# Window attention before a routed feed-forward: wider score tiles, spare matmuls and a shorter loop on TensorE

## The chip, the cores and the metric

One core of a Trainium2 chip runs the whole program. Its engines are TensorE (matrix products, PE in the profile, with PEld for its weight loads), VectorE (DVE), ScalarE (ACT), GpSimd (POOL) and SyncE (SP, which issues transfers). The metric is the device time of one launch in microseconds (us), lower is better.

## The reference, cut to what matters

The input is 4 images of 48 x 48 positions with 64 channels. The first half is window attention with 8 heads of 8 channels over windows of 64 positions, the second a mixture of 8 experts of which each token uses two.

```python
qkv = x.reshape(Bs * H * W, C) @ W_qkv + b_qkv          # x is layer-normed; 9216 tokens
q = _rope2(q); k = _rope2(k)                             # rotary over (8, 8)
attn = jnp.einsum('bhnd,bhmd->bhnm', q * SCALE, k)       # 144 windows, 8 heads, 64 x 64
attn = softmax(attn + mask)                              # only a third of the windows are masked
out = jnp.einsum('bhnm,bhmd->bhnd', attn, v) @ W_proj + b_proj
x = x + roll(out)
t = x; h = silu(t' @ w1[e]) * (t' @ w3[e]); y = h @ w2[e]   # t' = layernorm(t), top 2 of 8 experts
out = t + sum of gate * y over a token's two experts
```

## The kernel before

A tile is 128 tokens, that is two windows. The attention stage works on groups of G = 4 tiles, 18 groups in all. Every engine runs the same loop over groups and each has its own hand-written order of work inside the body. Engines meet at counting semaphores: `after(eng, s, t, back)` makes an engine wait until semaphore `s` shows that tile `t` is done. `groups` writes five bodies out one by one, then runs two hardware loops with two bodies in an iteration (the second with the attention mask), then writes five bodies out again (three for the drain of the pipeline beyond the last group). In the body for tile number b, several groups are in flight: the layer norm, the transposition and the q, k, v products belong to group b, the scores and the softmax to group b - G (`att_g`), the output projection to b - 2G (`out_g`), the router to b - 3G (`route`) and the places in the experts' lists to b - 4G (`send`).

TensorE's body has these blocks in this order, and each begins with its waits:

- `scores(att_g, 0)`: the products of q and k for tiles 0 and 1. Rows of `q_st` and `k_bd` hold 16 channels for each head (8 and a rotated twin), so 32 rows of the array hold two heads; `k_bd` holds k twice, each time with every other head set to zero, so that one product of 32 rows gives the scores of two heads (128 columns). The first half of the heads (rows 0 to 63 of the array) is done here, the second half in `scores_rest`, which waits for the first and comes after a `turn_probs`. In the last third of the groups a product with the mask (L381, 512 columns of bf16) comes first, into each of two banks.
- `turn_probs(t, jt)`: four transposes of the probabilities of one tile (L408), waits for ScalarE's exponential (`s_exp`) and for the copy of the previous tile's (`s_ptc`).
- the transposes of the normed input (L444), and `weigh_values` (L420): probabilities times v of one tile.
- the same again for tiles 2 and 3, and further `turn_probs` and `weigh_values`, with the transposes of the attention output (L470), of the second norm's output (L481), the projection (L490), the router (L497), and the products for q and k (L506, L507) between them.
- L517: the sum of k with its rotated twin, which needs VectorE's rotations of k and q (L873); then the v products (L521).

ScalarE's body: the masked copy of v into `v_bd` (L642, two copies, one for each window of a tile), the copy of turned probabilities `keep_turned` (L626), the copy of the transposed input (L650), `exponent` (L631), the second norm (L619), small copies, `k_bd` from the sum (L678, two copies of 128x512), the exponential of tile 3, the first norm of the next group (L609) and the rows to be sent (L688). `v_bd` has two buffers, which alternate between groups (`par`). VectorE's `soften` finds the maxima of a tile's scores (L863) and subtracts them (L866).

GpSimd sends each tile's rows to lists in memory, one for each expert, with eight indirect transfers for each group (L1083). When all groups are sent, the expert stage begins: 51 blocks of 384 rows go through the experts' weights (L555 to L579), and their results are added to the output by indirect transfers (L1133). The change leaves this stage as it is.

## Time and profile before

| | us |
|---|---|
| median of 3 runs | 725.24 |
| the 3 runs | 716.59, 725.24, 734.67 |
| the profiled execution, whole | 730.67 |
| the profiled execution, first to last instruction | 728.7 |
| PE busy, DVE busy, ACT busy, POOL busy | 621.5, 490.3, 392.6, 446.3 |
| attention stage on TensorE, from its first transposes to its last count | 13.0 to 337.6 |
| expert stage | from about 361 to the end |

The profiled execution took 1.9 us more than its span. Times in the rows below count from the first instruction. A row of the timeline merges instructions of one kind (`x16` is 16 instructions), and gives the start, the time from the first start to the last end, and in brackets how long the engine stood idle before them and what ended that. An fp32 matmul of this kernel shows as two instructions. As matmuls overlap, the time that a block takes from the others is the distance from its start to the start of the next block.

### The profile page before, as it was taken

The numbers are of one execution on the slowest core, as the hardware profiler recorded it, in microseconds if no ns is written. First come the engines' busy times: TensorE is split into PE (matmuls) and PEld (weight loads), VectorE is DVE, ScalarE is ACT, GpSimd is POOL, SyncE is SP. The second block draws the span as 40 slices with busy tenths as digits, with TensorE's granted clock in tenths as the row PEclk, the third lists the DMA queues.
The fourth block names the chain that finished last, engine by engine and source line by source line (L and its number), as shares of the span: only waits on it lengthen the run. The fifth ranks groups of instructions, "written<-read, shape, count | busy, mean of one in ns | idle before, by whom it ended". The sixth has DMA issues, their size and how long they took to land.

```text
span 728.7 us, 21437 instructions
## 1 busy us (share of the span) xinstructions
PE 621.5 (85%) x5937; PEld 389.8 (53%) x5937; DVE 490.3 (67%) x1662; ACT 392.6 (54%) x898; POOL 446.3 (61%) x416
## 2 busy tenths in 40 slices
PE   1999898889999999951099999999899999999992
PEld 0566676666666666640055555555555555545551
DVE  3467868787767878863066767767677776767672
ACT  1376757665656776632055655555555555645551
POOL 1011666767564677567736766666676766766766
PEclk9999969996968999965589999999999999999996
DMA  9500000100000000011323444343343434434442
GB/s 339 218 9 9 24 25 23 33 24 26 20 24 21 26 26 26 24 35 37 65 40 39 46 47 44 41 47 45 38 49 39 46 46 39 47 46 41 46 47 15
DMA packets 84055, 34.29 MB, mean 47 GB/s; under 512 B 80430, under 2 KB 80942, under 8 KB 83502
## 3 DMA queue, kind: packets, MB, share of 16 engines
q0 software_dynamic: 27504, 10.10, 14.6%
q1 hardware_dynamic: 56510, 23.68, 12.9%
q8 instruction: 21, 0.34, 0.2%
q14 instruction: 20, 0.16, 0.1%
HBM read 20.21 MB, written 13.34 MB: 46 GB/s over the span
## 4 chain that ended last, share of the span: by engine, by line
PE 29%; issue 9%; DMA 9%; POOL 7%; DVE 2%; POOLq 1%; ACT 1%; DVEq 1%; SPq 0%; ACTq 0%
PE bank L555 14%; DMA out<-y_out,token 8%; PE bank L569 7%; POOL out L1133 4%; POOL expert_rows L1083 3%; PE bank L537 2%; PE bank L560 1%; PE bank L556 1%; ACT gate_h L714 1%; DVE y_out L1034 1%; PE bank L420 1%; PE bank L579 1%; POOLq L1143 0%; PE bank L408 0%; PE bank L490 0%
## 5 line engine op out<-in xcount | busy, mean ns | idle before, releaser
L1133 POOL DMA_INDIRECT out<-y_out,token x159 | 246.8, 1552 | 120.0 <-DVE y_out L1034 63.0
L555 PE MATMUL bank<-xs,w_sb 64*128 64x384 f32 x510 | 182.2, 498 | 14.3 <-DVE y_out L1034 11.8
L556 PE MATMUL bank<-xs,w_sb 64*128 64x384 f32 x510 | 182.8, 499 | 0.0
L1083 POOL DMA_INDIRECT expert_rows<-rows,slot_u x144 | 141.7, 984 | 53.5 <-issue 36.8
L1052 DVE TENSOR_TENSOR hid<-gate_h,bank 128x384 f32<-128x384 f32 x255 | 140.3, 553 | 37.3 <-ACT gate_h L712 20.7
L712 ACT ACTIVATE gate_h<-bank 128x384 f32<-128x384 f32 x255 | 125.1, 491 | 68.6 <-PE bank L556 68.5
L555 PEld LDWEIGHTS bank<-xs,w_sb 64*128 64x128 f32 x510 | 91.0, 188 | 98.7 <-issue 55.1
L569 PE MATMUL bank<-hid,w_sb 128*64 128x384 f32 x612 | 110.0, 495 | 0.0
L556 PEld LDWEIGHTS bank<-xs,w_sb 64*128 64x128 f32 x510 | 91.0, 188 | 0.0
L626 ACT ACTIVATE pt<-bank 128x512 f32<-128x512 f32 x72 | 42.8, 595 | 60.1 <-PE bank L408 59.8
L1032 DVE COPY token<-meta 128x2 uint16 x156 | 30.3, 194 | 64.4 <-DMA out<-y_out,token 63.0
L721 ACT ACTIVATE y_odd<-bank 64x384 f32<-64x384 f32 x51 | 24.8, 487 | 85.8 <-PE bank L569 85.8
L863 DVE TENSOR_REDUCE smax<-bank 128x8 f32<-128x512 f32 x72 | 49.1, 682 | 24.7 <-PE bank L392 24.7
L420 PEld LDWEIGHTS bank<-v_bd,pt 128*64 128x64 f32 x1152 | 44.4, 151 | 38.5 <-issue 37.3
L569 PEld LDWEIGHTS bank<-hid,w_sb 128*64 128x64 f32 x612 | 40.6, 135 | 43.8 <-issue 37.9
L420 PE MATMUL bank<-v_bd,pt 128*64 128x18 f32 x1152 | 51.2, 223 | 10.9 <-ACT pt L626 10.8
L1078 POOL TENSOR_TENSOR ln_rstd<-ln_vare,minus_half 128x4 f32<-128x4 f32 x36 | 38.0, 1055 | 27.8 <-issue 14.1
L408 PE MATMUL bank<-consts,probs 128*128 128x128 f32 x288 | 52.1, 309 | 2.7 <-issue 1.3
L392 PE MATMUL bank<-k_bd,q_st 32*64 32x128 f32 x1152 | 50.8, 293 | 1.4 <-issue 1.2
L866 DVE TENSOR_TENSOR probs<-bank,smax 128x512 f32<-128x512 f32 x72 | 49.8, 691 | 3.0
L537 PE MATMUL bank<-consts,xin 128*128 128x128 f32 x156 | 28.8, 294 | 25.3 <-DMA xin<-expert_rows 25.3
L631 ACT ACTIVATE probs<-probs 128x512 f32<-128x512 f32 x72 | 45.0, 626 | 4.5 <-DVE probs L866 4.0
(124 smaller groups left out, 981.9 us busy)
## 6 DMA issues: line engine op xcount, KB each, us to landing
xin<-expert_rows SPq DMA_DIRECT2D x51, 99.0 KB
xin<-expert_rows SPq DMA_DIRECT2D x51, 96.0 KB
w_sb<-w SPq DMA_DIRECT2D x1, 3072.0 KB, 22.8
out<-y_out,token POOLq DMA_INDIRECT x159, 3.1
out<-res_all SPq DMA_DIRECT2D x18, 128.0 KB, 2.0
expert_rows<-rows,slot_u POOLq DMA_INDIRECT x144
x_all<-x_win SPq DMA_DIRECT2D x1, 1664.0 KB, 9.4
res_all<-x_res SPq DMA_DIRECT2D x1, 1664.0 KB, 12.9
```

The costliest lines, as they stand in the source:

```text
L392: mm = pe.matmul(ps[2 * pair_no + x][w * N:(w + 1) * N, at:at + P], q_st[heads, toks], k_bd[heads, :, toks], start=fresh, stop=fresh or (p ...
L408: mm = pe.transpose(ps_pt[:, pr * P:(pr + 1) * P], probs[:, jt % 2, 2 * pr:2 * pr + 2, :], ident)
L420: mm = pe.matmul(ps_pv[w * N:(w + 1) * N, jt * 72 + pr * 18:jt * 72 + (pr + 1) * 18], pt[:, jt % 2, pr % 2 * 2 + pr // 2, w * N:(w + 1) * ...
L555: pe.matmul(ps_h[c % RING], w13_sb[0:C, e, c, :], xs[0:C, :], start=True, stop=True)
L556: pe.matmul(ps_g[c % RING], w13_sb[C:2 * C, e, c, :], xs[C:2 * C, :], start=True, stop=True).then_inc(s_h, 1)
L569: mm = pe.matmul(ps_y[half * C:(half + 1) * C, :], w2_sb[:, e, c, :], hid[:, c, :], start=(c < 2), stop=(c >= CHUNKS - 2))
L712: mm = act.activation(gate_h[:, c % RING, :], ps_h[c % RING], ACT.Silu)
L863: dve.reduce_max(top_s, sc, AX).then_inc(s_max, 1)
L866: dve.tensor_tensor(probs[:, jt % 2, :, :].rearrange("p (x h) k -> p x h k", x=2), sc, top_s.unsqueeze(3).to_broadcast([P, 2, HEADS // 2, ...
L1052: mm = dve.tensor_tensor(hid[:, c, :], gate_h[:, c % RING, :], ps_g[c % RING], ALU.mult)
L1083: pool.indirect_dma_start(rows_dram, bass.IndirectOffsetOnAxis(ap=slot_u[:, spar, i // 2, i % 2:i % 2 + 1], axis=0), rows[:, spar, i // 2, ...
L1133: pool.indirect_dma_start(out, bass.IndirectOffsetOnAxis(ap=token[:, c:c + 1], axis=0), y_out[:, c, :], None, compute_op=ALU.add).then_inc ...
```

## The change

- The scores: a product now takes 64 rows of the array, with four heads, and gives 256 columns. `k_bd` holds k four times, each time with one head in four kept, so ScalarE makes four copies of 128x512 where it made two. Both halves of the heads are done in one block; `scores_rest` and its semaphore are gone. The probabilities' transposes come in the plain order of heads.
- Spare matmuls: `turn_probs` issues products of the identity with the broadcast mask (bf16, 128 rows, 512 columns) into the bank that the transposes will overwrite, after the wait for `s_ptc` and ahead of the wait for `s_exp`: four before the turns of tiles 3 and 0, two before those of tiles 1 and 2, twelve in a group. The first two bodies have none.
- TensorE's hardware loops have one body in an iteration.
- `v_bd` has one buffer. ScalarE's masked copies of v move from the head of the body to behind `exponent(att_g, 0)`, and wait for all products with the previous group's v.

```diff
--- before.py
+++ after.py
@@ -138,8 +138,8 @@
         xt = sb("xt", [P, GT])
         q_st = sb("q_st", [P, GT])
         k_st = sb("k_st", [P, GT])
-        k_bd = sb("k_bd", [P, 2, GT])
-        v_bd = sb("v_bd", [P, 2, G, 2, 4, 18])
+        k_bd = sb("k_bd", [P, 4, GT])
+        v_bd = sb("v_bd", [P, G, 2, 4, 18])
         smax = sb("smax", [P, 2, HEADS])
         probs = sb("probs", [P, 2, HEADS, N])
         pt = sb("pt", [P, 2, 4, P])
@@ -263,7 +263,7 @@
 
         block = ctx.enter_context(nc.Block())
 
-        def groups(eng, body):
+        def groups(eng, body, by_pairs=True):
 
 
             def ok(t):
@@ -272,9 +272,13 @@
                 body(g * G, ok, False, g % 2)
             for lo, hi, masked in ((FILL_GROUPS, LAST_UNMASKED + 1, False), (LAST_UNMASKED + 1, GROUPS - 1, True)):
                 assert (hi - lo) % 2 == 0
-                with eng.Fori(lo * G, hi * G, 2 * G) as b:
-                    body(b, ok, masked, lo % 2)
-                    body(b + G, ok, masked, (lo + 1) % 2)
+                if by_pairs:
+                    with eng.Fori(lo * G, hi * G, 2 * G) as b:
+                        body(b, ok, masked, lo % 2)
+                        body(b + G, ok, masked, (lo + 1) % 2)
+                else:
+                    with eng.Fori(lo * G, hi * G, G) as b:
+                        body(b, ok, masked, 0)
             for g in range(GROUPS - 1, GROUPS + DRAIN_GROUPS):
                 body(g * G, ok, True, g % 2)
 
@@ -379,36 +383,30 @@
                 if masked:
                     for x in range(2):
                         pe.matmul(ps[2 * pair_no + x], ident_b, mask_b.unsqueeze(1).to_broadcast([P, HEADS, N]), start=True, stop=False)
-                head_rows(pair_no, 0, not masked).then_inc(s_rows0, 2)
-
-            def head_rows(pair_no, part, fresh):
-
                 for k in range(2):
                     for x in range(2):
-                        heads = slice((2 * part + x) * 32, (2 * part + x + 1) * 32)
+                        heads = slice(x * C, (x + 1) * C)
                         for w in range(2):
                             toks = slice((2 * pair_no + k) * P + w * N, (2 * pair_no + k) * P + (w + 1) * N)
-                            at = (2 * k + part) * P
-                            mm = pe.matmul(ps[2 * pair_no + x][w * N:(w + 1) * N, at:at + P],
-                                           q_st[heads, toks], k_bd[heads, :, toks], start=fresh, stop=fresh or (part, k) == (1, 1))
-                return mm
-
-            def scores_rest(tg, pair_no, masked):
-
-                after(pe, s_rows0, tg + 2 * pair_no, -1)
-                hold(pe)
-                head_rows(pair_no, 1, not masked).then_inc(s_score, 2)
-
-            def turn_probs(t, jt):
+                            mm = pe.matmul(ps[2 * pair_no + x][w * N:(w + 1) * N, k * 2 * P:(k + 1) * 2 * P],
+                                           q_st[heads, toks], k_bd[heads, :, toks], start=not masked, stop=not masked or k == 1)
+                mm.then_inc(s_score, 2)
+
+            def turn_probs(t, jt, spare=0):
 
                 after(pe, s_ptc, t, 1)
+                if spare:
+                    hold(pe)
+                    for _ in range(spare):
+
+                        pe.matmul(ps_pt, ident_b, mask_b.unsqueeze(1).to_broadcast([P, HEADS, N]), start=True, stop=True)
                 after(pe, s_exp, t, 0)
                 hold(pe)
                 for pr in range(4):
                     mm = pe.transpose(ps_pt[:, pr * P:(pr + 1) * P], probs[:, jt % 2, 2 * pr:2 * pr + 2, :], ident)
                 mm.then_inc(s_pt, 1)
 
-            def weigh_values(t, jt, vpar):
+            def weigh_values(t, jt):
 
                 after(pe, s_ptc, t, 0)
                 after(pe, s_vbd, t - jt, -(G - 1))
@@ -418,8 +416,8 @@
                 for pr in range(4):
                     for w in range(2):
                         mm = pe.matmul(ps_pv[w * N:(w + 1) * N, jt * 72 + pr * 18:jt * 72 + (pr + 1) * 18],
-                                       pt[:, jt % 2, pr % 2 * 2 + pr // 2, w * N:(w + 1) * N],
-                                       v_bd[:, vpar, jt, w, pr, :], start=True, stop=True)
+                                       pt[:, jt % 2, pr, w * N:(w + 1) * N],
+                                       v_bd[:, jt, w, pr, :], start=True, stop=True)
                 mm.then_inc(s_pv, 1)
 
             def body(b, ok, masked, par):
@@ -427,15 +425,14 @@
                 if isinstance(b, int) and b == G:
                     pe.wait_ge(wr_in, 32)
                     pe.matmul(ps_bias, wqkv_sb[0:C, W_VBIAS:W_VBIAS + 1], wproj_sb[0:C, :], start=True, stop=True).then_inc(s_bias, 1)
+                early = isinstance(b, int) and b < LAG_PROJ
                 if isinstance(b, int) and b == LAG_PROJ:
                     pe.wait_ge(cb_in, 48)
 
                 if ok(att_g):
                     scores(att_g, 0, masked)
                 if ok(b - LAG_PT):
-                    turn_probs(b - LAG_PT, 3)
-                if ok(att_g):
-                    scores_rest(att_g, 0, masked)
+                    turn_probs(b - LAG_PT, 3, 0 if early else 4)
                 if ok(b):
                     after(pe, s1xn, b, -(G - 1))
                     after(pe, s_kbd, b - G, -(G - 1))
@@ -444,14 +441,13 @@
                         mm = pe.transpose(ps_xt[:, g * P:(g + 1) * P], xn[:, g, :, :], ident)
                     mm.then_inc(s_xt, G)
                 if ok(b - LAG_PV):
-                    weigh_values(b - LAG_PV, 3, par)
+                    weigh_values(b - LAG_PV, 3)
 
                 if ok(att_g):
                     if isinstance(b, int) and b == G:
                         pe.wait_ge(s_biased, 1)
                     scores(att_g, 1, masked)
-                    turn_probs(att_g, 0)
-                    scores_rest(att_g, 1, masked)
+                    turn_probs(att_g, 0, 0 if early else 4)
                 if ok(send):
                     after(pe, s_members, send, -(G - 1))
                     pe.wait_ge(s_counted, send + G)
@@ -470,7 +466,7 @@
                         mm = pe.transpose(ps_ot[:, g * P:(g + 1) * P], att[:, g, :], ident)
                     mm.then_inc(s_ot, G)
                 if ok(att_g):
-                    weigh_values(att_g, 0, 1 - par)
+                    weigh_values(att_g, 0)
 
                 if ok(route):
                     after(pe, s2xn, route, -(G - 1))
@@ -481,7 +477,7 @@
                         mm = pe.transpose(ps_xn2t[:, m * P:(m + 1) * P], xn2[:, 2 * m:2 * m + 2, :], ident)
                     mm.then_inc(s_x2t, G)
                 if ok(att_g):
-                    turn_probs(att_g + 1, 1)
+                    turn_probs(att_g + 1, 1, 0 if early else 2)
                 if ok(out_g):
                     after(pe, s_otc, out_g, -(G - 1))
                     after(pe, s_sub, att_g + 1, 0)
@@ -506,10 +502,10 @@
                     pe.matmul(ps_q, wqkv_sb[0:C, W_QK:W_QK + P], xt[0:C, :], start=True, stop=True)
                     pe.matmul(ps_k, wqkv_sb[C:2 * C, W_QK:W_QK + P], xt[C:2 * C, :], start=True, stop=True).then_inc(s_qk, G)
                 if ok(att_g):
-                    weigh_values(att_g + 1, 1, 1 - par)
-
-                if ok(att_g):
-                    turn_probs(att_g + 2, 2)
+                    weigh_values(att_g + 1, 1)
+
+                if ok(att_g):
+                    turn_probs(att_g + 2, 2, 0 if early else 2)
                 if ok(b):
                     after(pe, s_kst, b, -(G - 1))
                     after(pe, s_qst, b, -(G - 1))
@@ -521,8 +517,8 @@
                             mm = pe.matmul(ps_v[own, w * C:(w + 1) * C], xt[own, w * N:(w + 1) * N], wqkv_sb[own, W_V:W_V + C], start=True, stop=True)
                     mm.then_inc(s_v, G)
                 if ok(att_g):
-                    weigh_values(att_g + 2, 2, 1 - par)
-            groups(pe, body)
+                    weigh_values(att_g + 2, 2)
+            groups(pe, body, by_pairs=False)
 
             pe.wait_ge(s_counted, TILES + G)
             after(pe, s_place, TILES - 1, 0)
@@ -634,14 +630,6 @@
 
             def body(b, ok, masked, par):
                 att_g, out_g, route, send = b - G, b - 2 * G, b - 3 * G, b - 4 * G
-                if ok(att_g):
-                    after(act, s_v, att_g, -(G - 1))
-                    after(act, s_pv, att_g - 2 * G, -(G - 1))
-                    v = ps_v.rearrange("p (x d) -> p x d", d=2 * HD)
-                    for h in range(2):
-                        mm = act.activation(v_bd[:, 1 - par, :, :, :, h * HD:(h + 1) * HD].rearrange("p g w a d -> p (g w a) d"),
-                                            v[:, :, h * HD:(h + 1) * HD], ACT.Copy, scale=v_mask[:, h:h + 1])
-                    mm.then_inc(s_vbd, G)
                 if ok(b - LAG_PT):
                     keep_turned(b - LAG_PT, 3)
                 if ok(b):
@@ -650,6 +638,13 @@
                     act.activation(xt[:], ps_xt, ACT.Copy).then_inc(s_xtc, G)
                 if ok(att_g):
                     exponent(att_g, 0)
+                    after(act, s_v, att_g, -(G - 1))
+                    after(act, s_pv, att_g - G, -(G - 1))
+                    v = ps_v.rearrange("p (x d) -> p x d", d=2 * HD)
+                    for h in range(2):
+                        mm = act.activation(v_bd[:, :, :, :, h * HD:(h + 1) * HD].rearrange("p g w a d -> p (g w a) d"),
+                                            v[:, :, h * HD:(h + 1) * HD], ACT.Copy, scale=v_mask[:, h:h + 1])
+                    mm.then_inc(s_vbd, G)
                     keep_turned(att_g, 0)
                 if ok(route):
                     normalize2(route)
@@ -674,8 +669,8 @@
                 if ok(b):
                     after(act, s_sum, b, -(G - 1))
                     after(act, s_score, b - G, -(G - 1))
-                    for k in range(2):
-                        mm = act.activation(k_bd[:, k, :], ps_sum, ACT.Copy, scale=parity[:, k:k + 1])
+                    for k in range(4):
+                        mm = act.activation(k_bd[:, k, :], ps_sum, ACT.Copy, scale=head_mask[:, k:k + 1])
                     mm.then_inc(s_kbd, G)
                 if ok(att_g):
                     exponent(att_g + 3, 3)
@@ -880,10 +875,9 @@
             ln1_average(0)
             dve.wait_ge(c_in, 16)
             dve.wait_ge(w_in, 16)
-            for k in range(2):
-                for w in range(2):
-                    for g in range(G):
-                        mm = dve.tensor_copy(v_bd[:, k, g, w, :, 16:18], v_mask.unsqueeze(1).to_broadcast([P, 4, 2]))
+            for w in range(2):
+                for g in range(G):
+                    mm = dve.tensor_copy(v_bd[:, g, w, :, 16:18], v_mask.unsqueeze(1).to_broadcast([P, 4, 2]))
             mm.then_inc(init_s, 1)
             ln1_center_squares(0)
             ln1_squares(0)
```

## Rows read from the trace of the kernel before

**Rows 1.** Windows: each engine's busy time, granted TensorE clock, DMA share, in three stretches.

```profile
core 0: us, PE busy (x) PEld busy (x) DVE busy (x) ACT busy (x) POOL busy (x), PEclk, DMA share, GB/s
...
204.20:221.20 17.00, 17.00 (x144) 11.99 (x142) 11.29 (x46) 7.21 (x17) 11.71 (x15) 0.51 0.09 26
...
45.00:222.00 177.00, 162.44 (x2171) 116.07 (x2168) 136.00 (x505) 111.72 (x278) 104.14 (x131) 0.86 0.08 23
222.00:313.00 91.00, 84.12 (x1220) 57.87 (x1220) 72.35 (x271) 60.51 (x151) 55.60 (x73) 0.98 0.09 26
```

**Rows 2.** Timeline of TensorE, the sum of k and twin (L517), once a group.

```profile
79.98 1.10 PE L517 MATMUL bank<-k_st,consts 128*128 128x512 f32 x2 [0.79 <-DVE q_st L873]
...
115.00 1.10 PE L517 MATMUL bank<-k_st,consts 128*128 128x512 f32 x2 [0.78 <-DVE q_st L873]
...
130.58 1.10 PE L517 MATMUL bank<-k_st,consts 128*128 128x512 f32 x2 [0.79 <-DVE q_st L873]
...
217.21 2.04 PE L517 MATMUL bank<-k_st,consts 128*128 128x512 f32 x2
...
282.87 1.10 PE L517 MATMUL bank<-k_st,consts 128*128 128x512 f32 x2 [0.78 <-DVE q_st L873]
...
298.64 1.10 PE L517 MATMUL bank<-k_st,consts 128*128 128x512 f32 x2 [0.78 <-DVE q_st L873]
```

**Rows 3.** Timeline of TensorE in the unmasked group from 116.02 to 130.58 us.

```profile
116.02 1.15 PE L521 MATMUL bank<-wqkv_sb,xt 64*64 64x64 f32 x32
...
118.10 0.67 PE L392 MATMUL bank<-k_bd,q_st 32*64 32x128 f32 x16 [0.35 <-issue]
118.69 0.66 PE L408 MATMUL bank<-consts,probs 128*128 128x128 f32 x4
119.28 0.67 PE L392 MATMUL bank<-k_bd,q_st 32*64 32x128 f32 x16
119.88 0.66 PE L444 MATMUL bank<-consts,xn 128*128 128x128 f32 x4
121.16 0.65 PE L420 MATMUL bank<-v_bd,pt 128*64 128x18 f32 x16 [0.62 <-ACT pt L626]
...
124.19 0.65 PE L420 MATMUL bank<-v_bd,pt 128*64 128x18 f32 x16
125.08 0.41 PE L481 MATMUL bank<-consts,xn 128*128 128x128 f32 x2 [0.25 <-ACT xn L619]
125.56 0.63 PE L408 MATMUL bank<-consts,probs 128*128 128x128 f32 x4
...
127.50 0.69 PE L506 MATMUL bank<-xt,wqkv_sb 64*128 64x512 f32 x1
127.50 0.69 PE L507 MATMUL bank<-xt,wqkv_sb 64*128 64x512 f32 x1
...
128.56 0.65 PE L420 MATMUL bank<-v_bd,pt 128*64 128x18 f32 x16
```

**Rows 4.** Timeline of ScalarE in the same group.

```profile
116.13 1.27 ACT L678 ACTIVATE k_bd<-bank,consts 128x512 f32<-128x512 f32 x2 [1.28 <-PE bank L517]
117.28 0.63 ACT L631 ACTIVATE probs<-probs 128x512 f32<-128x512 f32 x1
...
119.70 0.83 ACT L642 ACTIVATE v_bd<-bank,consts 128x256 f32<-128x256 f32 x2
120.42 0.59 ACT L626 ACTIVATE pt<-bank 128x512 f32<-128x512 f32 x1
...
123.87 1.06 ACT L619 ACTIVATE xn<-ln_c,ln_rstd 128x64 f32<-128x64 f32 x4 [0.18 <-POOL ln_rstd L1078]
```

**Rows 5.** Timeline of VectorE in the same group, the rotation of q.

```profile
129.73 0.74 DVE L873 SCALAR_TENSOR_TENSOR q_st<-bank,wqkv_sb,consts 128x512 f32<-128x512 f32 x1
```

**Rows 6.** Timeline of TensorE in a masked group, mask products and the block behind them.

```profile
269.81 0.61 PE L381 MATMUL bank<-constb 128*128 128x512 bf16 x2
270.35 0.67 PE L392 MATMUL bank<-k_bd,q_st 32*64 32x128 f32 x16
```

**Rows 7.** Timeline of GpSimd in the drain, the first transfer of the unbroken chain.

```profile
313.32 1.18 POOL L1083 DMA_INDIRECT expert_rows<-rows,slot_u  x1 [2.14 <-issue]
```

More of the change, by code:

```diff
@@ L83 @@
 FIRST_TILES = 5 * G
-K_IDENT, K_ROPE, K_SUM, K_PARITY, K_VMASK, K_IOTA, K_BASE = 0, 128, 256, 384, 386, 388, 396
-K_COLS = 404
+K_IDENT, K_ROPE, K_SUM, K_HEAD, K_VMASK, K_IOTA, K_BASE = 0, 128, 256, 384, 388, 390, 398
+K_COLS = 406
 W_QK, W_V, W_BIAS, W_VBIAS = 0, 128, 192, 194
@@ L120, in build @@
         sum_twins = consts[:, K_SUM:K_SUM + P]
-        parity = consts[:, K_PARITY:K_PARITY + 2]
+        head_mask = consts[:, K_HEAD:K_HEAD + 4]
         v_mask = consts[:, K_VMASK:K_VMASK + 2]
@@ L236, in build @@
         s_qk, s_qst, s_kst = sem("q_and_k_ps"), sem("q_rope_done"), sem("k_rope_done")
-        s_sum, s_kbd, s_rows0 = sem("k_sum_ps"), sem("k_bd_done"), sem("first_score_rows_ps")
+        s_sum, s_kbd = sem("k_sum_ps"), sem("k_bd_done")
         s_v, s_vbd = sem("v_ps"), sem("v_bd_done")
@@ L1191, in constants @@
             kf[p, K_SUM + p // (2 * HD) * 2 * HD + other * HD + d] = 1
-        kf[p, K_PARITY + p // (2 * HD) % 2] = 1
+        kf[p, K_HEAD + p // (2 * HD) % 4] = 1
     kf[np.arange(P), K_VMASK + np.arange(P) // N] = 1
```

## The prediction

> **What bounds the kernel now.** I read the windows first, then the timeline of one group on TensorE, then the other engines in that group. The change touches the attention stage alone. In it TensorE is busy for 162.4 of 177 us before the masked groups and 84.1 of 91 us in them, the other engines for less [rows 1]; a group's period is set by TensorE's blocks and a few waits between them. The period, from one L517 to the next, is 15.58 us in an unmasked group and 15.77 in a masked one [rows 2]. In the unmasked one TensorE stands idle for 0.35 us ahead of the first scores, 0.62 ahead of L420 (for ScalarE's copy of the turned probabilities), 0.25 ahead of L481 [rows 3] and 0.79 ahead of L517, for VectorE's rotation of q [rows 2]. It never waits for an exponential in these rows.
>
> The clock is the second bound. In the stretch from 204.2 to 221.2 the granted clock is 0.51, which is the 1.2 GHz level, though TensorE is busy throughout; over the unmasked groups it is 0.86 and over the masked ones 0.98 [rows 1]. What that costs comes from the periods: eight unmasked periods take 137.23 us (79.98 to 217.21) where eight of 15.58 would take 124.6, so 12.6 us are lost, and five masked ones take 81.43 where five of 15.77 would take 78.9, so 2.6 are lost [rows 2]. That is **15.2 us**. The profiled execution took 730.67 us; with TensorE at 2.4 GHz through all groups it would take 715.5. The fastest of the three runs, 716.59, lies close to that, and the median, 725.24, is 5.4 under the profiled one.
>
> **The price of a block.** A score block (16 instructions of 128 columns) takes 0.59 from its start to the next, four transposes 0.59, two instructions of 512 columns beside two others (L506, L507) 1.06 [rows 3]. An estimate that fits all three: an fp32 instruction takes two cycles a column, four small tiles run side by side in the scores, and a block has some 0.17 us of its own. Scores: 4 rounds x 256 cycles at 2.4 GHz = 0.43, plus 0.17 is 0.60. A bf16 instruction takes one cycle a column: two of 512 are 0.43, and the row shows 0.54 with the change to the smaller tiles [rows 6].
>
> **The parts.** All times count from the start of L521 (116.02) in the unmasked group.
>
> *k in four slots.* Two copies take 1.27 us, from 0.11 on, and the next instruction starts 1.15 after the first, so a copy more is 0.58 [rows 4]. Four end at 0.11 + 1.27 + 1.16 = 2.54. From a ScalarE copy's end to TensorE's start are 0.15 (121.01 to 121.16) [rows 3, 4], so scores can start at 2.69 where they start at 2.08 now: the four copies put a new wait at the head of each body, ahead of everything that TensorE has queued. It covers the 0.35 us of the loop's turn, so the loop with one body costs nothing that I can see; if that cover were gone it would be 0.35 x 8 = 3 us.
>
> *Scores.* A block has 16 instructions of 256 columns instead of two blocks of 16 with 128: 4 rounds x 0.213 = 0.85, plus 0.17 is 1.02, against 2 x 0.59 [rows 3]. The bounds are 0.60, if weight loads set today's block, and 1.88, if two tiles run side by side and not four. L506 and L507 do run together on 64 rows each [rows 3], so I take 1.02.
>
> *Spares.* Four are 4 x 0.213 = 0.85 us, two 0.43, with up to 0.11 more as in rows 6; since spare and transpose use the same full tile, I take none of that. At the bottom they are free, if TensorE has to wait for `s_exp` anyway.
>
> *v_bd.* ScalarE's 0.72 us (119.70 to 120.42) leave the place ahead of the copy for tile 3 [rows 4], where they are part of the 0.62 that L420 waits. They now stand behind `exponent(att_g, 0)` and end ahead of the copy for tile 0, which comes later than today; `keep_turned` of tile 0 is queued behind their wait for the last products of the former group, and those are done by then. No cost.
>
> **The sum for an unmasked group.** Scores 2.69 to 3.71, four spares to 4.56, turn of tile 3. Its copy starts 0.78 after the turn (0.66 and a handover of some 0.1), takes 0.59 and hands over in 0.15, so L420 starts at 6.08, now 5.14. Then 0.57 for L420 and 1.02 for scores: 7.67, four spares: 8.52, turn of tile 0. Copy at 9.30 to 9.89; the second norm starts 0.5 after the copy's start and takes 1.06 [rows 4]: 10.86, so L481 starts at 11.01, now 9.06. Another 0.48 (125.08 to 125.56) and two spares: the turn of tile 1 starts at 11.92, now 9.54. From there to L517 nothing changes but the last two spares, which lie in L517's wait of 0.79 (VectorE's q ends at 130.47) [rows 2, 3, 5]: 5.02 us later, **16.94 against 14.56, that is 2.4 us a group**. Without any spares the same path gives 15.16, that is 0.6 a group; 1.8 of the 2.4 are the spares. In a masked group both mask products, 0.54 each [rows 6], now stand on this path behind waits that are used up: 18.0 against 14.75 (283.89 to 298.64, L517's 1.02 taken off the period) [rows 2], that is 3.3.
>
> From the third body on, eleven unmasked periods and five masked ones carry the spares: 11 x 2.4 + 5 x 3.3 = 42.9. Beyond the last L517 GpSimd's transfers take over at 313.32 [rows 7]; up to the place in the last body that releases them I estimate 2.5. Together **45 us**.
>
> **The clock.** The spares are of the same kind as the mask products (4 x 512 columns a group there, 12 x 512 here), and the clock is 0.98 with L381 and 0.86 without [rows 1]. So I expect it to hold at 2.4 GHz: 715.5 + 45 = **760 us**. The Trainium skill, "TensorE: Matmul & The Clock Gate", Part 4 (PE-mode transpose), states that transposes are not counted as busy the way matmuls are; that would explain a low clock at full busy time, and by it too the spares would hold the clock. The trace agrees in so far as the masked groups have the same transposes and the higher clock.
>
> **Rivals.** (a) *The spares lie in waits.* The later `k_bd` pushes the exponential of tile 3 to 1.26 + 1.16 + 0.63 = 3.05 (117.28 is 1.26) [rows 4], and TensorE gets there at 3.71; for tile 0 my path without spares has the exponential at 6.6 and TensorE at 7.2. If VectorE or ScalarE is later than that by more than 0.6 us, the spares begin to cost nothing, and at 1.5 they are free: 715.5 + 16.5 x 0.6 = **725**, no change. Against it speaks that no wait for an exponential is seen in a full-clock group. With score blocks at 0.60 as well, 0.42 x 2 x 16 = 13 less: **712**, and some further waits filled make it faster by 2%. (b) *The clock falls all the same.* Then the 15.2 stay, and 2 to 3 groups pay their ten spares twice, 2.1 us each: 760 + 15 + 5 = **780**. (c) *Two tiles side by side, not four.* (1.88 - 1.02) x 2 x 16 = 28 more: **788**. That is the case in which the wider tile doesn't do what it says.
>
> The Trainium skill, "TensorE: Matmul & The Clock Gate", Part 3 (measured speedup), gives 3.07 for four row tiles side by side. An estimate by it would be 0.85 x 4 / 3.07 + 0.17 = 1.28 for a block and 8 us more in all, 768; the block of rows 3 fits four without loss.
>
> **How the numbers follow.** The forecast, 760 with its own range from 742 to 774, has a chance of 0.58; (a) without gain on the scores, 716 to 739, has 0.20, with it, 700 to 716, 0.07; (b) has 0.10, (c) 0.05. The range from 720 to 780 leaves out (c), half of (b) and the lower end of (a). A measurement of this kernel can tell about 2% from no change. Slower by over 2% (above 739.7) are the forecast, (b) and (c): 0.72, with the rest of their weight for an error of mine in the sum; within 2%: 0.20; faster: 0.08.
>
> **What the changed profile would show.** A period of about 18.0 us in unmasked groups and 19.1 in masked ones; a clock near 1.00 from 45 us to the end of the last group; a wait of TensorE for `k_bd` ahead of the scores; score blocks of 1.0 us; spare blocks of 0.85 followed by the transposes without a wait. Wrong it would be if the period were near 16: then TensorE does wait for exponentials, and the spares fill that. A clock of 0.86 would show (b), score blocks near 1.9 would show (c).

## The result and the profile after

The changed kernel takes **754.4 us** (median of 10 runs, 751.9 to 756.6), the kernel before 727.5 in the same session (716.6 to 742.9). The ratio is 1.042, with a 95% interval from 1.037 to 1.046: slower, as forecast, and 5.6 us under the forecast of 760. A ratio leaves out the runs that lie more than 1.5% above the fastest of their kernel; for the kernel before, whose times spread over 26 us, those are the runs in which the clock fell most, so a kernel can have a lower median than it and a ratio above 1.

Windows of the changed kernel, columns as in [rows 1]:

```profile
core 0: us, PE busy (x) PEld busy (x) DVE busy (x) ACT busy (x) POOL busy (x), PEclk, DMA share, GB/s
45.00:220.00 175.00, 149.59 (x1852) 101.88 (x1852) 126.94 (x467) 115.19 (x280) 93.82 (x118) 0.99 0.08 21
220.00:300.00 80.00, 68.71 (x812) 45.33 (x812) 55.69 (x210) 51.13 (x126) 46.22 (x61) 1.00 0.08 21
```

The clock is 0.99 where it was 0.86, so it is held. TensorE is busy for 150 of 175 us, spares included, where it was busy for 160 (162.44 of 177 in [rows 1]). That comparison is a trap: at a lower clock the same instructions last longer and fill the gaps, as in the stretch of [rows 1] with 17.00 busy of 17.00 at 0.51. One group of each kernel at full clock, before (115.00) and after (137.62):

```profile
115.00:130.58 15.58, 13.51 (x210) 9.75 (x210) 13.17 (x53) 10.84 (x27) 11.21 (x15) 1.00 0.10 26
137.62:155.32 17.70, 15.12 (x189) 10.43 (x190) 13.22 (x52) 11.89 (x30) 11.09 (x15) 1.00 0.08 24
```

TensorE has 1.6 us more of work in a group and stands idle for 2.6 us where it stood idle for 2.1: the change has put waits in too.

The sum of k and twin once a group, on TensorE, two unmasked and two masked ones (L513 is what L517 was in [rows 2]):

```profile
137.62 1.10 PE L513 MATMUL bank<-k_st,consts 128*128 128x512 f32 x2 [0.40 <-issue]
...
155.32 1.10 PE L513 MATMUL bank<-k_st,consts 128*128 128x512 f32 x2 [0.39 <-issue]
...
264.31 1.10 PE L513 MATMUL bank<-k_st,consts 128*128 128x512 f32 x2 [0.39 <-issue]
...
283.22 1.10 PE L513 MATMUL bank<-k_st,consts 128*128 128x512 f32 x2 [0.39 <-issue]
```

A full-clock period is 17.70 (17.86 in every other group) unmasked and 18.91 masked, against 15.58 and 15.77. The kernel before also has full-clock groups of 15.29 (146.77 to 162.06); the forecast took 15.58 for all of them. The group from 138.65 on, TensorE (the counterpart of [rows 3]; L402 are the spares, L391 the scores, L406 the turns, L418 the products with v):

```profile
138.65 1.15 PE L517 MATMUL bank<-wqkv_sb,xt 64*64 64x64 f32 x32
139.73 0.65 PE L418 MATMUL bank<-v_bd,pt 128*64 128x18 f32 x16
141.71 1.09 PE L391 MATMUL bank<-k_bd,q_st 64*64 64x256 f32 x16 [1.34 <-ACT k_bd L673]
142.74 1.04 PE L402 MATMUL bank<-constb 128*128 128x512 bf16 x4
143.61 0.60 PE L406 MATMUL bank<-consts,probs 128*128 128x128 f32 x4
144.05 0.60 PE L441 MATMUL bank<-consts,xn 128*128 128x128 f32 x4
144.99 0.65 PE L418 MATMUL bank<-v_bd,pt 128*64 128x18 f32 x16 [0.34 <-ACT pt L622]
145.57 1.09 PE L391 MATMUL bank<-k_bd,q_st 64*64 64x256 f32 x16
146.59 1.04 PE L402 MATMUL bank<-constb 128*128 128x512 bf16 x4
147.47 0.60 PE L406 MATMUL bank<-consts,probs 128*128 128x128 f32 x4
...
148.85 0.65 PE L418 MATMUL bank<-v_bd,pt 128*64 128x18 f32 x16 [0.21 <-ACT pt L622]
149.79 0.41 PE L477 MATMUL bank<-consts,xn 128*128 128x128 f32 x2 [0.30 <-ACT xn L615]
150.04 0.59 PE L402 MATMUL bank<-constb 128*128 128x512 bf16 x2
150.47 0.60 PE L406 MATMUL bank<-consts,probs 128*128 128x128 f32 x4
```

and ScalarE in it (the counterpart of [rows 4]):

```profile
138.76 2.42 ACT L673 ACTIVATE k_bd<-bank,consts 128x512 f32<-128x512 f32 x4 [0.90 <-PE bank L513]
...
144.25 0.60 ACT L622 ACTIVATE pt<-bank 128x512 f32<-128x512 f32 x1 [0.67 <-PE bank L406]
...
145.75 0.84 ACT L645 ACTIVATE v_bd<-bank,consts 128x256 f32<-128x256 f32 x2
```

The score block takes 1.02 (145.57 to 146.59), four spares 0.87 to 0.88, and the turns behind them start without a wait. The largest new wait, 1.34 us, is the one for `k_bd` at the head of the body. The masked copies of v now stand in a gap of ScalarE. Measured against the forecast path, in us from the start of the v products:

| start of | forecast | measured |
|---|---|---|
| first scores | 2.69 | 3.06 |
| turn of tile 3 | 4.56 | 4.96 |
| products with v, tile 3 | 6.08 | 6.34 |
| turn of tile 0 | 8.52 | 8.82 |
| second norm's transposes | 11.01 | 11.14 |
| turn of tile 1 | 11.92 | 11.82 |
| next sum of k and twin | 16.94 | 16.67 |

### The profile page after: what moved, and what is told of

Its sections match the earlier page's. It is cut to its first block, busy times and chain, and to the rows that moved or that the text cites. A ratio compares the mean times of both kernels' runs of the same rounds, so it can differ in the third digit from the quotient of the medians.

```text
span 752.0 us, 20805 instructions
## 1 busy us (share of the span) xinstructions
PE 622.8 (83%) x5569; PEld 382.1 (51%) x5569; DVE 490.8 (65%) x1654; ACT 412.9 (55%) x934; POOL 445.6 (59%) x416
## 4 chain that ended last, share of the span: by engine, by line
PE 44%; issue 11%; DMA 9%; POOL 7%; ACT 4%; DVE 4%; POOLq 1%; DVEq 1%; ACTq 0%; SPq 0%
PE bank L551 14%; DMA out<-y_out,token 8%; PE bank L565 7%; PE bank L402 4%; POOL out L1127 4%; PE bank L391 3%; PE bank L406 3%; POOL expert_rows L1077 2%; PE bank L418 2%; PE bank L533 2%; ACT xn L615 2%; PE bank L486 1%; PE bank L502 1%; PE bank L556 1%; ACT k_bd L673 1%
## 5 line engine op out<-in xcount | busy, mean ns | idle before, releaser
L418 PEld LDWEIGHTS bank<-v_bd,pt 128*64 128x64 f32 x1152 | 40.5, 137 | 35.6 <-issue 34.4
L418 PE MATMUL bank<-v_bd,pt 128*64 128x18 f32 x1152 | 46.6, 213 | 13.3 <-ACT pt L622 13.3
L402 PE MATMUL bank<-constb 128*128 128x512 bf16 x208 | 57.6, 386 | 0.0
L673 ACT ACTIVATE k_bd<-bank,consts 128x512 f32<-128x512 f32 x72 | 43.6, 688 | 21.2 <-PE bank L513 21.2
L1072 POOL TENSOR_TENSOR ln_rstd<-ln_vare,minus_half 128x4 f32<-128x4 f32 x36 | 37.5, 1041 | 27.6 <-issue 15.3
L391 PE MATMUL bank<-k_bd,q_st 64*64 64x256 f32 x576 | 40.5, 397 | 13.9 <-ACT k_bd L673 10.7
```

The source lines that it names most:

```text
L391: mm = pe.matmul(ps[2 * pair_no + x][w * N:(w + 1) * N, k * 2 * P:(k + 1) * 2 * P], q_st[heads, toks], k_bd[heads, :, toks], start=not mas ...
L402: pe.matmul(ps_pt, ident_b, mask_b.unsqueeze(1).to_broadcast([P, HEADS, N]), start=True, stop=True)
L418: mm = pe.matmul(ps_pv[w * N:(w + 1) * N, jt * 72 + pr * 18:jt * 72 + (pr + 1) * 18], pt[:, jt % 2, pr, w * N:(w + 1) * N], v_bd[:, jt, w, ...
L673: mm = act.activation(k_bd[:, k, :], ps_sum, ACT.Copy, scale=head_mask[:, k:k + 1])
```

## Experiments

"Clock" in this table is the granted clock from 45 to 220 us of each one's profile, mostly unmasked groups; periods are those with no fall of the clock. A profile is one execution: those of e5 and e10 took 740.1 and 802.8 us, well over their kernels' medians, so their clocks stand for executions with more falls than usual.

| kernel | median us (runs) | ratio to before, interval | full-clock period, unmasked | clock |
|---|---|---|---|---|
| changed, again (e12) | 755.9 (4) | 1.039, 1.036 to 1.043 | 17.7 to 17.9 | 0.99 |
| e1 changed, no spares | 734.3 (4) | 1.013, 1.009 to 1.018 | 16.1 | 0.90 |
| e3 changed, k_bd wait last | 748.1 (4) | 1.032, 1.029 to 1.036 | 17.3 to 17.4 | 1.00 |
| e4 changed, two bodies | 750.9 (4) | 1.037, 1.033 to 1.041 | 17.3, 17.9 by turns | 1.00 |
| e2 before, twelve spares | 730.1 (9) | 1.011, 1.005 to 1.016 | 16.2 to 16.3 | 1.00 |
| e10 before, twelve small spares | 776.2 (5) | 1.067, 1.059 to 1.074 | none undisturbed | 0.69 |
| e9 before, four copies | 769.5 (4) | 1.060, 1.055 to 1.065 | 16.4 | 0.78 |
| e5 before, three spares in a wait | 731.3 (10) | 1.004, 0.999 to 1.009 | 15.2 to 15.4 | 0.82 |
| e6 before, seven spares in waits | 719.7 (4) | 0.987, 0.979 to 0.996 | 15.6 to 16.1 | 0.99 |
| e7 before, v copies moved | 713.1 (4) | 0.980, 0.970 to 0.989 | 15.3 to 15.6 | 1.00 |
| e11 the same again | 719.9 (6) | 0.990, 0.985 to 0.994 | 15.3 to 15.6 | 1.00 |
| e8 before, v moved, three spares | 717.7 (4) | 0.981, 0.971 to 0.991 | 15.5 to 15.7 | 0.93 |

### The spares taken out, and put in alone

```diff
-                    turn_probs(b - LAG_PT, 3, 0 if early else 4)
+                    turn_probs(b - LAG_PT, 3, 0)          # and so at the other three turns
```

> The changed kernel without its twelve spare matmuls. Theory 1 (the spares stand on TensorE's path and hold the clock): a full-clock unmasked group falls from 17.7 us to about 16.2 (the four blocks take 0.87 x 2 + 0.44 = 2.2 from the path, less 4 x 0.15 that the transposes behind them cost less, and 0.1 that a wait takes back), the granted clock in the groups falls back to 0.85 to 0.95, and the time is about 725.5 at full clock plus some 10 to 15 for the clock, 735 to 741. Rival A (the spares lie in waits and cost nothing, the loss is in the rest of the change): period still 17.5, clock lower, time 755 to 770. Rival B (the 64-row products hold the clock by themselves): clock 1.0 in the groups without the spares, time 724 to 730.

```profile
45.00:220.00 175.00, 147.66 (x1815) 101.77 (x1815) 133.53 (x497) 120.88 (x293) 100.03 (x126) 0.90 0.08 21
```

```profile
133.05 1.50 PE L517 MATMUL bank<-wqkv_sb,xt 64*64 64x64 f32 x32
...
148.08 1.10 PE L513 MATMUL bank<-k_st,consts 128*128 128x512 f32 x2 [0.78 <-DVE q_st L868]
149.11 1.15 PE L517 MATMUL bank<-wqkv_sb,xt 64*64 64x64 f32 x32
```

734.3 us, just under the 735 to 741 I gave, and the period 16.1 at full clock (133.05 to 149.11): theory 1. The spares are 1.6 us of a group, the rest of the change 0.5 to 0.8 (16.1 against 15.58 and 15.29). In the masked groups, at a clock of 1.00, the periods are 17.07 to 17.25: there the rest is about 1.4, because the mask products now stand on the path too. The clock is 0.90 again in the unmasked groups, so the time falls by 20 and not by 26. Rival B is out: the products on 64 rows don't hold the clock there.

The other way round, the kernel before got the block of spares in `turn_probs`, with 4, 4, 2 and 2 at the same turns:

> The kernel before with the twelve spare matmuls alone (4, 4, 2, 2 at the same turns). Theory 1: clock 0.98 to 1.0 in the groups; each unmasked period 15.6 + about 1.3 (1.7 of spares on the path, less what L420's wait of 0.62 absorbs), so 715.5 + 16 x 1.3 = 736, range 732 to 744; runs agree within 3 us, where those of the kernel before spread over 20. Rival A: no longer period, 714 to 719. Rival B (the clock was held by the 64-row products and not by the spares): clock 0.86 to 0.9 and 750 to 760.

```profile
45.00:220.00 175.00, 167.73 (x2375) 117.02 (x2375) 138.93 (x511) 115.98 (x286) 105.21 (x131) 1.00 0.09 23
```

```profile
152.39 0.66 PE L450 MATMUL bank<-consts,xn 128*128 128x128 f32 x4
152.97 0.65 PE L425 MATMUL bank<-v_bd,pt 128*64 128x18 f32 x16
...
154.15 1.04 PE L409 MATMUL bank<-constb 128*128 128x512 bf16 x4
155.02 0.60 PE L413 MATMUL bank<-consts,probs 128*128 128x128 f32 x4
```

The clock holds at 1.00, and the nine runs lie within 5.6 us, where 3 were expected. The period grows by 0.7 to 0.9, not by 1.3: the wait for ScalarE's copy ahead of the products with v, 0.62 in [rows 3] and up to 1.1 in other groups, is gone in the group shown (L425 follows L450 without one; from 45 to 220 us such waits sum to 1.2, before to 7.2), and the turns behind spares cost 0.44 to 0.53 in place of 0.59. The first I had counted too small, the second not at all; 730 lies 2 us under the range I gave. At full clock the spares alone are a third of the change's cost; the ratio is 1.011, although the median lies under the 736.7 of the kernel before in that session.

### The same spares on a sixteenth of the array

```diff
-    pe.matmul(ps_pt, ident_b, mask_b.unsqueeze(1).to_broadcast([P, HEADS, N]), start=True, stop=True)
+    pe.matmul(ps_pt[0:32, :], ident_b[0:32, 0:32], mask_b[0:32, :].unsqueeze(1).to_broadcast([32, HEADS, N]), start=True, stop=True)
```

> The kernel before with the same twelve spares as in the earlier run, of 512 columns each, but on 32 rows and 32 columns of the array instead of 128 and 128. Theory 1a (what holds the clock is that TensorE has fewer and shorter gaps): clock 0.98 to 1.0, periods 16.2 to 16.6, time 728 to 734. Rival (the work in the array counts, and a sixteenth of it is too little): the clock falls to 0.95 or less in the unmasked groups and the time is 735 to 760.

```profile
45.00:220.00 175.00, 173.22 (x1713) 108.66 (x1713) 99.29 (x359) 84.12 (x205) 71.39 (x90) 0.69 0.06 16
```

The rival, and beyond its range: 776 us against 760, and in the profiled execution, the longest of five, the lowest clock of all, 0.69. (Over the whole of an execution the clock is 0.90 in the other four, 0.95 to 0.96 in those of e2.) That TensorE is busy for 173 of 175 us proves little by itself, since the low clock stretches its work. At full clock, e10 and then e2:

```profile
131.26:147.75 16.49, 16.21 (x226) 10.49 (x222) 11.39 (x40) 10.78 (x28) 7.08 (x10) 1.00 0.07 20
130.51:146.66 16.15, 15.53 (x221) 10.91 (x222) 13.36 (x53) 10.84 (x28) 11.24 (x15) 1.00 0.09 25
```

Busy for 0.98 of the time against 0.96, and none of e10's waits from 45 to 220 us is longer than 0.41 us; still e10 loses the clock once in every two groups and e2 never. So being busy does not hold it, and gaps are not what lowers it here. What about the small spares fails is not separated: they do less work in the array, and they also change the tile's size before and after each block (four take 0.97, 132.43 to 133.39, where full ones take 0.87). Nor does a run test what the prediction took from the Trainium skill, "TensorE: Matmul & The Clock Gate", Part 4, on transposes: e10 and e2 have the same ones.

### Four copies alone

```diff
-                    for k in range(2):
-                        mm = act.activation(k_bd[:, k, :], ps_sum, ACT.Copy, scale=parity[:, k:k + 1])
+                    for k in range(4):
+                        mm = act.activation(k_bd[:, k, :], ps_sum, ACT.Copy, scale=parity[:, k % 2:k % 2 + 1])
```

Slots 2 and 3 are read by nothing.

> The kernel before, with four ScalarE copies of the sum into k_bd instead of two (the two more go to slots that nothing reads): the suspected cost of the spread k by itself, without wider products, spares or moved copies of v. Theory 1: ScalarE's copy for tile 3 comes 1.16 later, with all that hangs on it, and the scores start at 2.6 to 3.1 after the start of the v products instead of 1.7 to 2.1; full-clock unmasked periods grow from about 15.4 to about 16.6, 19 us over 16 groups, some 735 at full clock and up to 15 more if the clock still falls. Rival (two copies more fit in ScalarE's idle time, the growth seen in the changed kernel comes from the wider products and the single buffer): periods below 15.9 at full clock.

```profile
155.65 0.67 PE L392 MATMUL bank<-k_bd,q_st 32*64 32x128 f32 x16 [0.90 <-issue]
...
159.32 0.65 PE L420 MATMUL bank<-v_bd,pt 128*64 128x18 f32 x16 [1.23 <-ACT pt L626]
```

The mechanism holds: the scores start 2.6 us after the v products (153.02; 3.1 in every other group), ScalarE's copy makes TensorE wait 1.23 us, and the full-clock period is 16.4 (16.9 masked), 1.0 more than before where 1.2 was expected. The rival needed 15.9 or less. The time, 769, is above what I gave: with these waits the clock falls to 0.78, which costs some 30 to 40 us beside the 16 for the periods. So the four copies alone cost more than the whole change does. That the change gets away with less I put down to the masked copies of v, which left the place between them and the copy for tile 3 (period 16.1 in e1), and to the clock that the spares hold; no run has the four copies and the moved v alone.

### The head of the body

```diff
                 after(pe, s_qst, tg, -(G - 1))
-                after(pe, s_kbd, tg, -(G - 1))
                 after(pe, s_sub, tg + 2 * pair_no + 1, G)
...
                     after(pe, s_logc, tg - 3 * G, -(G - 1))
+                after(pe, s_kbd, tg, -(G - 1))
```

> The changed kernel with TensorE's wait for k_bd put behind its other four waits at the head of the body. In its profile the four copies end 2.53 us after the start of the v products, as forecast, but the scores start at 3.06, 0.37 later than forecast. Theory 1a (the three waits behind the one for k_bd are worked off one by one after it): scores start at about 2.7, period 0.3 to 0.4 shorter, 5 to 6 us less in all, ratio to the changed kernel 0.993. Rival: the start of the 64-row block itself takes 0.5 us after the copy, nothing changes.

```profile
139.23 1.09 PE L391 MATMUL bank<-k_bd,q_st 64*64 64x256 f32 x16 [0.91 <-ACT k_bd L673]
```

The wait is 0.91 where it was 1.34, the period 17.3 to 17.4, and the time 748.1, 6 to 8 us less: theory 1a. Some 5 of them are the waits, by the periods (from 82.56 to 320.50 in the changed kernel, 237.9, and from 83.45 to 314.32 here, 230.9, of which a fall of the clock is 1.8); the rest is the fall that this profile doesn't have. The next one shows that it isn't the waits alone.

```diff
-            groups(pe, body, by_pairs=False)
+            groups(pe, body)
```

> The changed kernel with two bodies in an iteration of TensorE's loops, as before. Theory 1 (the loop's turn is covered by the wait for k_bd): no difference, within 1.5 us of the changed kernel. Rival (the turn of a loop costs 0.35 us a group although it is covered in the profile): 3 us less.

```profile
104.34 1.09 PE L391 MATMUL bank<-k_bd,q_st 64*64 64x256 f32 x16 [0.91 <-issue]
...
122.05 1.09 PE L391 MATMUL bank<-k_bd,q_st 64*64 64x256 f32 x16 [1.34 <-ACT k_bd L673]
```

Against my theory: with two bodies in an iteration, every other group has the short wait and a period of 17.3, the others 17.9, and 5 us go (3.5 against the first session's median). In a body that follows another without the loop's turn the waits behind the one for `k_bd` cost nothing; behind the turn they cost 0.43 us. So both it takes: a turn of the loop, and further waits behind the long one. (e9, whose loop has two bodies, shows the same turns: 0.90 and 1.34.) The one-body loop costs 0.43 in each group that had no turn before, and putting the long wait last gives all of it back.

### Spares where TensorE waits anyway, and the masked copies of v moved alone

Three spares at the turn of tile 2 only (e5), and four more at the turn of tile 3 in the unmasked groups (e6):

```diff
-                    turn_probs(b - LAG_PT, 3)
+                    turn_probs(b - LAG_PT, 3, 0 if early or masked else 4)   # e6 only
...
-                    turn_probs(att_g + 2, 2)
+                    turn_probs(att_g + 2, 2, 0 if early else 3)              # e5, e6
```

> The kernel before with three spare matmuls a group, ahead of the turn of tile 2 alone, where the wait of 0.79 ahead of the sum of k and twin should hide them. Theory 1: full-clock periods stay at 15.3 to 15.6 (masked 15.8); if three a group are enough to hold the clock, 714 to 718, if not, somewhere between that and the kernel before (716 to 742 so far). Rival (any spare on TensorE lengthens the group by its own 0.21): periods 16.0, time 725 or more.

> The kernel before with seven spares in an unmasked group (four ahead of the turn of tile 3, where TensorE then waits 0.6 to 1.0 for ScalarE's copy anyway, three ahead of the turn of tile 2) and three in a masked one. Theory 1: both places are waits today, so periods stay at 15.3 to 15.8, the clock is 0.98 to 1.0 in the groups, time 714 to 719, and runs agree within 4 us. Rival (spares cost what they take wherever they stand): 1.5 us a group more, 735 to 740.

e5: three in L517's wait are free (period 15.2 to 15.4), and they don't hold the clock (0.82; times from 724.5 to 740.2). e6: seven hold it (0.99), 719.7 us, four runs within 2.1 us. The four ahead of tile 3's turn cost some 0.4 a group, so the wait they stand in takes half of their 0.87, and 719.7 is just above the 719 I gave. On the periods the rivals are out; the time of e5, 731, is in its rival's range, but through the clock.

The masked copies of v behind the exponential of tile 0, in two buffers as before (e7):

```diff
-                if ok(att_g):
-                    after(act, s_v, att_g, -(G - 1))
-                    after(act, s_pv, att_g - 2 * G, -(G - 1))
...
                     exponent(att_g, 0)
+                    after(act, s_v, att_g, -(G - 1))
+                    after(act, s_pv, att_g - 2 * G, -(G - 1))
...
+                    mm.then_inc(s_vbd, G)
                     keep_turned(att_g, 0)
```

> The kernel before with ScalarE's masked copies of v moved behind the exponential of tile 0, in two buffers as before. Theory 1: the copy of the turned probabilities of tile 3 comes 0.7 earlier, the wait of 0.6 to 1.0 ahead of the products with v goes, and a full-clock period falls by 0.4 to 0.7; the place work of the router waits for the masked copies and can take some of it back. Without a change of the clock 6 to 9 us less than the kernel before; since waits of TensorE go, the clock may also hold better. Rival (the wait only moves to the next block): no change in the periods.

```profile
134.28 0.41 PE L481 MATMUL bank<-consts,xn 128*128 128x128 f32 x2 [0.83 <-ACT xn L619]
...
147.12 0.63 PE L408 MATMUL bank<-consts,probs 128*128 128x128 f32 x4 [0.62 <-ACT probs L631]
```

```profile
45.00:220.00 175.00, 154.23 (x2376) 110.30 (x2376) 147.79 (x547) 121.65 (x299) 110.99 (x140) 1.00 0.09 25
```

The rival is right on the periods: they are 15.3 to 15.6 as before, and the wait has only moved, to 0.83 ahead of the second norm's transposes in one group and 0.62 ahead of the turn of tile 0 in the next. Yet this is the fastest kernel by its median, 2.0% under the kernel before, because the clock is 1.00 up to 220 us, without a single spare and with the same work for TensorE (13.48 us in a group of 15.62). It is not held to the end: from 220 to 300 us it is 0.95, where the kernel before has 0.97.

> The kernel before with the masked copies of v moved, once more and with more rounds, since its gain of 2% came without a shorter full-clock period. Theory 1 (it holds the clock by itself, by moving a wait of 1 us from one place to another): clock 0.98 to 1.0 in the unmasked groups again and 712 to 718. Rival (the one profile and its four times were luck, as the kernel before varies by 25 us): times from 712 to 735.

Six more runs gave 713.9 to 722.4, and its profile 1.00 again up to 220 us; the ratio is 0.990. Between theory 1 and the rival: the hold of the clock is no luck of one profile, but it isn't firm either, and the gain is 1 to 2%.

> The last two together: masked copies of v moved, and three spares ahead of the turn of tile 2. Theory 1: periods near 15.0, clock 0.95 or better, 707 to 713, faster than both kernels. Rival: periods 15.6 or more and 716 or above.

Both together were meant to beat either. They don't: 711.5 to 720.1, median 717.7, between the 713.1 of e7 and the 719.9 of e11, and periods of 15.5 to 15.7; that is the rival, near enough. The clock is 0.93 up to 220 us where e7 had 1.00, and 1.00 from 220 to 300 where e7 had 0.95. The three spares bought nothing.

> The changed kernel as it is, beside the others on one chip. Expected: 752 to 757, periods 17.7 to 17.9, clock 0.99 or more.

As expected: median 755.9, one of the four (757.7) just over the range.

## Why the prediction was right

**The path.** The forecast was made as a path through one group, 2.4 us longer; measured, from 15.58 to 17.70 and 17.86, it is 2.1 to 2.3 (2.3 from the mean of 15.58 and 15.29). In masked groups 3.3 was forecast and 3.1 measured. e1 shows the parts: spares 1.6 (1.8 forecast), the rest 0.5 to 0.8 (0.6 forecast).

That the split fits is in part luck. The path without spares was given as 15.16, but the prediction's own steps, with the spares' 0.85, 0.85 and 0.43 taken out, add up to 14.81: 0.25 for the rest and 2.1 for the spares. Measured without spares it is 15.03 (133.05 to 148.08 in e1), because the loop's turn, which the steps don't have, is in it.

**The steps that held.** A copy more is 0.58: four took 2.42 and end 2.53 after the v products began, 2.54 forecast. The score block is 1.02, as forecast, so four small tiles still run side by side and rival (c) is out. Four spares are 0.87 to 0.88 (0.85 forecast). No turn behind spares waits for an exponential, so rival (a) is out, where it stood for all the spares; the two at tile 2 are free. The single buffer costs nothing that shows: ScalarE starts the masked copies at 145.75 without a wait.

**The loop's turn**, costed at nothing because the wait for `k_bd` covers it, costs 0.43 us a group. That step failed: the cover hides the turn itself and not what has to be worked off behind the awaited semaphore. The scores start at 3.06 and not at 2.69.

**The blocks beside spares** are shorter than taken. A turn takes 0.44 and not 0.59, and its copy starts sooner: from the turn of tile 3 to its products with v 1.38 (1.52 forecast), from the turn of tile 0 to the second norm's transposes 2.32 (2.49), from the turn of tile 1 to the sum of k and twin 4.85 (5.02); and the second norm's transposes take 0.25 ahead of spares (149.79 to 150.04), 0.48 forecast. Together that is 0.7, of which e1 shows 0.2 without any spares. It outweighs the loop's turn. That these misses point opposite ways is luck, and it is why the period is right to 0.3 us.

**The clock.** The 15.2 us that I took as given back are given back: the changed kernel has one fall of 3.4 us in the groups, with one period of 19.5 for 17.8. Rival (b) is out. The reason that I gave, more work of the mask products' kind, stands for twelve spares by e1 and e2, which take them out and put them in alone; e10 shows that twelve others don't do. It doesn't explain why e7 holds the clock up to 220 us without them.

**The 7 us between 760.5 and the profiled execution's 753.8.** The first full body, which has no spares, took 13.7 us (17.93 to 31.66) and not 16.8 (18.63 to 35.43), mostly because TensorE came to full speed earlier (the scores at 24.57 take 1.09, four transposes at 23.98 0.66, where in the kernel before blocks at half speed go on to 33.74, transposes at 30.68 with 1.12; the clock column of the windows reads 1.00 for both and doesn't show it): with the start, 3.8 less by then. No step of the forecast has that; in e12 the same body takes 14.3. From there to the last sum of k and twin the three first periods are 0.9 shorter in all than before plus 2.4 each, the eight unmasked ones 1.7 shorter, the masked ones 1.3, and the fall of the clock adds 1.8. Behind it 1.4 came on top of before (752.0 less 320.50, against 728.7 less 298.64) where I had 2.5.

**Open.** What makes the clock fall or stay in the kernels without spares wasn't found. The kernel before and e7 have the same instructions on TensorE and nearly the same full-clock period; only the waits lie elsewhere. The first has 0.86, the second 1.00 in two profiles, so where the waits lie matters. Which of them does, and why, no run separates. In e5 the clock falls in every group up to 125 us and then in every other one, 34.4 us apart, in step with its groups; e8 and e5, with single profiles of 0.93 and 0.82, can't be ranked by them.

## What to carry to other kernels

Cost a change on a saturated engine as a path of start times through one period, with every hand-over of another engine in it, and not as a difference of busy times: two more copies on an engine that was busy for 10.8 of 15.6 us cost a microsecond a group here. Spare matmuls on the whole array held the clock, those on 32 rows and columns didn't, and nothing between was run. They cost little where the engine waits for another one in any case; put them there and count them (seven in two waits gave 720 us, twelve on the path 730). First try to move the waits: that alone gave 713 to 720 without a spare. Read busy shares only at one clock, since a low clock makes an engine look busier. At the head of a loop's body, wait last for what comes last.

## What the runs showed of the hardware that was not expected

- A busy TensorE doesn't keep its clock. With spares on 32 rows and columns it was busy for 16.21 of 16.49 us at full clock, had no wait over 0.41 us from 45 to 220 us, and fell to a mean of 0.69; e7, busy for 13.48 of 15.62 and with waits of 0.8, had 1.00.
- What stands beside four full-tile transposes sets what they take: 0.44 us between full-tile work on both sides (143.61 to 144.05), 0.49 behind 64x64 scores and ahead of a full tile (137.14 to 137.63 in e1), 0.53 behind full-tile spares and ahead of small scores (118.81 to 119.34 in e2), 0.59 between small score blocks (118.69 to 119.28 in the kernel before) and behind spares on 32 rows and columns (133.39 to 133.98 in e10).
- Three waits that follow a long one cost 0.43 us in all when the body begins with the loop's turn (e3, e4), and nothing when it doesn't (0.90 to 0.91 in the changed kernel's written-out bodies, as in the second bodies of e4's loops).
